# Adding the first expert layer's results in the scatter itself, and splitting the start of the second block into two halves of tokens

**Trace summary.** How to read it: one execution, slowest core, us unless ns; L and a number is a source line. 1 busy time by engine, 2 the same in 40 slices (tenths; PEclk the granted TensorE clock), 3 DMA queues, 4 the chain that set the end, 5 groups by cost and what they waited for, 6 DMA issues and landing times.

```text
span 530.2 us, 7894 instructions
## 1 busy us (share of the span) xinstructions
PE 466.5 (88%) x2275; PEld 309.8 (58%) x2275; DVE 288.3 (54%) x916; ACT 184.0 (35%) x424; POOL 146.1 (28%) x163
## 2 busy tenths in 40 slices
PE   1991899999999999999999999999856799999960
PEld 1360566676666666666666666666535345788840
DVE  8695354555444555454554545443289557735535
ACT  2650122224334334333333343343422264124420
POOL 5003232322232223232322323211100000776550
PEclk9996899999999999999999999999969799999995
DMA  8889595334442344143244111100172710333227
GB/s 225 257 198 159 147 288 172 98 99 145 138 143 70 108 145 145 38 149 105 63 145 145 42 36 37 42 20 24 57 275 70 244 40 1 105 104 91 80 80 238
DMA packets 24871, 63.19 MB, mean 119 GB/s; under 512 B 5120, under 2 KB 11648, under 8 KB 24768
## 3 DMA queue, kind: packets, MB, share of 16 engines
q1 hardware_dynamic: 17632, 44.07, 27.8%
q0 software_dynamic: 6720, 18.36, 11.5%
q10 hardware_dynamic: 480, 0.26, 0.2%
HBM read 45.51 MB, written 12.98 MB: 110 GB/s over the span
## 4 chain that ended last, share of the span: by engine, by line
PE 79%; DVE 14%; DMA 3%; issue 2%; ACT 1%; POOL 0%; SPq 0%; DVEq 0%; POOLq 0%; ACTq 0%
PE ps L1297 27%; PE ps L1317 16%; DVE acc L942 4%; PE ps L1308 4%; PE ps L1180 4%; PE ps L1336 4%; PE ps L1369 4%; PE ps L1357 3%; PE ps L1421 3%; PE ps L1284 2%; PE ps L1194 2%; DMA xg<-m0x,m0ids 2%; PE ps L1127 2%; PE ps L1117 1%; PE ps L1413 1%
## 5 line engine op out<-in xcount | busy, mean ns | idle before, releaser
L1297 PE MATMUL ps<-m0wug,xgT 128*128 x376 | 159.7, 547 | 0.7 <-ACT xgT L601 0.7
L992 DVE CUSTOM_DVE_ANT_0 xT<-ps,mask_qk 128x128 f32<-128x128 f32 (+3 forms) x128 | 62.2, 486 | 87.5 <-PE ps L1336 87.4
L571 POOL DMA_INDIRECT m0y<-vf,m0dest x47 | 49.3, 1049 | 183.5 <-DVE vf L985 183.5
L708 ACT ACTIVATE pT<-ps 128x512 f32<-128x512 f32 (+3 forms) x128 | 56.0, 442 | 120.9 <-PE ps L1357 120.8
L1317 PE MATMUL ps<-m0wd,hT 112*128 x376 | 90.1, 382 | 0.0
L1297 PEld LDWEIGHTS ps<-m0wug,xgT 128*128 128x128 f32 x376 | 65.9, 192 | 39.9 <-issue 39.2
L1317 PEld LDWEIGHTS ps<-m0wd,hT 112*128 112x128 f32 x376 | 68.9, 190 | 13.5 <-issue 5.1
L557 POOL DMA_INDIRECT xg<-m0x,m0ids x47 | 45.5, 969 | 93.7 <-PE ps L1284 58.2
L686 ACT COPY hT<-ps 112x512 f32<-112x512 f32 x47 | 27.5, 585 | 50.6 <-PE ps L1308 50.0
L985 DVE COPY vf<-ps 128x256 f32<-128x256 f32 x47 | 20.0, 425 | 44.3 <-PE ps L1317 44.3
L557 POOL DMA_INDIRECT later<-m1x,m1ids x23 | 21.8, 948 | 75.8 <-DVE m1ids L910 69.1
(11 more groups left out here) (245 smaller groups left out, 631.9 us busy)
## 6 DMA issues: line engine op xcount, KB each, us to landing
m0wug<-in_wug SPq DMA_DIRECT2D x16, 896.0 KB, 4.9
m0wd<-in_wd SPq DMA_DIRECT2D x16, 448.0 KB, 6.1
m0wug<-m0y SPq DMA_DIRECT2D x8, 512.0 KB, 4.4
qa<-q_parts SPq DMA_DIRECT2D x24, 128.0 KB, 3.1
m0wug<-in_wug SPq DMA_DIRECT2D x1, 2048.0 KB, 9.5
pT<-m1y SPq DMA_DIRECT2D x8, 256.0 KB, 4.6
acc<-in_x SPq DMA_DIRECT2D x2, 512.0 KB, 4.2
qa<-kup SPq DMA_DIRECT2D x2, 512.0 KB, 8.3
```

Of the source, the lines that this page charges most:

```text
L571: pool.indirect_dma_start(out=m.y_dram, out_offset=bass.IndirectOffsetOnAxis(ap=m.dest[:, n:n + 1], axis=0), in_=ysb[:, n % YBUF, :], in_o ...
L708: nc.scalar.activation(pT[:, kb % 2, j, kb * P:S], ps[:, 1 + n % 2, kb * P:S], ACT.Exp).then_inc(p_sb, 1)
L992: nc.vector.tensor_tensor_reduce(xT[:, 0, 0:L], ps[:, 0, 0:L], mask_qk[:, S - L:S], 1.0, NEG, ALU.add, ALU.max, rowmax[:, g, i:i + 1]).the ...
L1297: last = mm_(ps[:, bank, 0:m.H], xgT[:, t % 2, c, :], m.wug[:, bass.ds(slot, 1), c, part, :].rearrange("p a n -> p (a n)"), start=c == 0, ...
```

**Starting point.**

- median of 3 runs: 532.7 us (530.93 to 534.33)
- profiled execution, its own time: 531.95 us
- its span: 530.2 us
- mean granted TensorE clock: 0.956 of full speed
- PE, DVE, ACT, POOL busy: 88%, 54%, 35%, 28% of the span
- chain that ended last: PE 79%, DVE 14%, DMA 3%
- operation of `combine` (L942) in that chain: 4% of the span

**Computes.**

```python
xn = _layernorm(x)                                  # block 0
x = x + attention0(xn) + moe0(xn)                   # 16 heads, 4 kv heads, causal softmax;
                                                    # 16 experts, top 4, hidden 448, weights = softmax(top 4)
xn = _layernorm(x)                                  # block 1
x = x + linear_attention1(xn) + moe1(xn)            # elu+1 features, 16 heads;
                                                    # 8 experts, top 2, hidden 128, and one shared expert
```

**Change tried.** The scatter of block 0 now accumulates (`compute_op=ALU.add`) straight into one row per token in DRAM, which starts as a copy of `x`. Results are weighted when they leave PSUM, by weights that a second indirect DMA per tile gathers from DRAM (128 single floats). Each scatter waits until the one before it has landed, and the four result buffers stay. The sums come back as 1 MB in four loads into `acc`. `combine` is gone from block 0. The output of attention for the first 512 tokens is transposed and projected among the last attention steps. Additions, statistics, scaling, transposes, queries and keys of block 1 go by halves of 512 tokens, the first half's right behind attention's last step. Block 1's weights are loaded as soon as the last down projection of block 0 is done. Gathers of block 1 are waited for in fives in place of fours.

```diff
@@ the steps
-    added = 0
-    for n, slot in enumerate(left):
-        items += slot
-        due = max(0, n - 12) * m.NT // (len(left) - 13)
-        items += [("add", t) for t in range(added, due)]
+    beside = {2: [("turn_first",)], 8: [("project_first",)]}
+    for n, slot in enumerate(left):
+        items += beside.get(n, []) + slot
@@ sync
+            def sums_back():
+                sp.wait_ge(m0.y_out[0], 16 * m0.tiles)
+                for i in range(NT // 2):
+                    sp.dma_start(acc[:, 2 * i:2 * i + 2, :],
+                                 m0.y_dram[2 * i * P:(2 * i + 2) * P, :].rearrange("(t p) c -> p t c", p=P)).then_inc(m0.back[i], 16)
...
+            sp.wait_ge(m0.weighed, 1)
+            sp.dma_start(m0.w_dram.rearrange("(t p k) o -> p t (k o)", p=P, k=m0.K), m0.weight[:, :, 0:m0.K]).then_inc(m0.w_stored, 16)
...
+            sp.dma_start(m0.y_dram[0:NTOK, :].rearrange("(t p) c -> p t c", p=P), acc[:]).then_inc(m0.x_kept, 16)
...
-            results_back(m0)
-
-            for t in range(NT):
-                wait_added(sp, m0, t)
+            sums_back()
+            sp.wait_ge(m0.y_ps, m0.tiles + 1)
             sp.dma_start(ws_ug, a["ws_ug"]).then_inc(ws_in, 16)
@@ gpsimd
+                    if m is m0 and t < m.tiles:
+                        if t >= XBUF:
+                            pool.wait_ge(m.y_sb, t - XBUF + 1)
+                        gather_weights(t)
...
+                    if m is m0:
+                        if n == 0:
+                            pool.wait_ge(m.x_kept, 32)
+                        else:
+                            pool.wait_ge(m.y_out[0], 16 * n)
+                        pool.indirect_dma_start(out=m.y_dram, out_offset=to, in_=ysb[:, n % YBUF, :], in_offset=None,
+                                                compute_op=ALU.add).then_inc(m.y_out[0], 16)
@@ vector
                     dve.wait_ge(m.y_ps, t + 2)
-                    at_least(dve, m.y_out[t % YBUF], 16 * (t // YBUF))
-                    nc.vector.tensor_copy(ysb[:, t % YBUF, :], ps[:, 6, 0:D]).then_inc(m.y_sb, 1)
+                    at_least(dve, m.y_out[0], 16 * (t - YBUF + 1))
+                    dve.wait_ge(m.w_got[t % XBUF], 16 * (t // XBUF + 1))
+                    nc.vector.tensor_scalar(ysb[:, t % YBUF, :], ps[:, 6, 0:D], m.w_row[:, t:t + 1], None, ALU.mult).then_inc(m.y_sb, 1)
...
-                elif kind == "add":
-                    combine(m, which[0])
+                elif kind == "turn_first":
+                    for c in range(CC):
+                        dve.wait_ge(ot_ps, c + 1)
+                        nc.vector.tensor_copy(xT[:, c, 0:S], ps[:, 4 + c, :]).then_inc(ot_sb, 1)
+
+            add_and_measure(0)
+            add_and_measure(1)
+            root(1, slice(0, TPS))
+            scale(slice(0, TPS))
+            evacuate_xT(1, 0)
+            add_and_measure(2)
+            add_and_measure(3)
+            dve.wait_ge(ot_ps, 2 * CC)
+            root(2, slice(TPS, NT))
+            scale(slice(TPS, NT))
...
+            query_features(0)
+            query_features(1)
+            key_features(0)
+            evacuate_xT(1, 1)
+            key_features(1)
+            turn_logits(m1)
+            key_features(2)
             choose(m1)
@@ tensor
+                elif kind == "turn_first":
+                    pe.wait_ge(o_norm, G // NB)
+                    pe.wait_ge(m0.ga_sb, m0.tiles)
+                    pe.wait_ge(m0.h_sb, m0.tiles)
+                    turn_output(0)
+                elif kind == "project_first":
+                    pe.wait_ge(w_in1, 64)
+                    pe.wait_ge(m0.hT_sb, m0.tiles)
+                    pe.wait_ge(m0.y_sb, m0.tiles)
+                    project_output(0)
...
+            pe.wait_ge(ot_sb, CC)
+            turn_output(1)
+            project_output(1)
...
+            pe.wait_ge(wo_add, 2)
+            transpose_x(1, 0)
+            pe.wait_ge(xT_act, 3)
+            pe.wait_ge(xT_dve, 3)
+            query_block(0)
+            query_block(1)
+            key_block(0)
+            key_block(1)
+            transpose_x(1, 1)
+            pe.wait_ge(wo_add, NT // 2)
+            logits(m1, 1, 0)
+            logits(m1, 1, 1)
```

More of the change, by code:

```diff
@@ L67, in landing @@
         return t, 16
-    four = (t - EARLY) // 4
-    return EARLY + four, 16 * min(4, m.tiles - EARLY - 4 * four)
+    five = (t - EARLY) // 5
+    return EARLY + five, 16 * min(5, m.tiles - EARLY - 5 * five)
 def at_least(eng, sem, value):
@@ L307, in build @@
             m.x_dram = nc.dram_tensor(t + "x", [NTOK, D], F32, kind="Internal").ap()
[L308 to L312, removed]
+            m.y_dram = nc.dram_tensor(t + "y", [NTOK + P if m is m0 else m.K * NTOK + m.tiles * P, D], F32, kind="Internal").ap()
+            if m is m0:
+                m.w_dram = nc.dram_tensor(t + "w", [m.K * NTOK, 1], F32, kind="Internal").ap()
+                m.w_at = sb(t + "w_at", [P, m.tiles], U32)
+                m.w_row = sb(t + "w_row", [P, m.tiles])
+                m.weighed, m.w_stored, m.x_kept = sem(t + "weighed"), sem(t + "w_stored"), sem(t + "x_kept")
+                m.w_got = [sem(t + f"w_got{i}") for i in range(XBUF)]
+            if m is m1:
+                m.z = pT[:].rearrange("p a j n -> p (a j n)")[:, 0:NT * m.K * D].rearrange("p (t k c) -> p t k c", t=NT, k=m.K)
             m.w_loaded = sem(t + "w_loaded")
@@ L326, in build @@
             if m is m1:
-                m.early_in = [sem(f"early_in{i}") for i in range(EARLY + -(-(m1.tiles - EARLY) // 4))]
+                m.early_in = [sem(f"early_in{i}") for i in range(EARLY + -(-(m1.tiles - EARLY) // 5))]
             if m is m0:
@@ L341, in build @@
             m.y_sb = sem(t + "y_sb")
-            m.y_out = [sem(t + f"y_out{i}") for i in range(YBUF)]
-            m.back = [sem(t + f"back{i}") for i in range(NT)]
-            m.added = sem(t + "added")
+            m.y_out = [sem(t + f"y_out{i}") for i in range(1 if m is m0 else YBUF)]
+            m.back = [sem(t + f"back{i}") for i in range(NT // 2 if m is m0 else NT)]
+            if m is m1:
+                m.added = sem(t + "added")
         x_in = [sem(f"x_in{i}") for i in range(NB)]
@@ L402, in build @@
         WO1_BANKS = (7, 2, 0, 1)
+        XT_BANKS = (((0, 2), (1, 3)), ((6, 7), (6, 7)))
+        WO_BANKS = (6, 7, 1, 2)
+        Q1_BANKS = (0, 3, 6, 7)
+        K1_BANKS = (4, 5, 0, 5, 0, 3, 1, 2)
+        LOGITS_BANKS = ((5, 6), (1, 2))
+        FEATURES = ([("q", 0), ("q", 1)] + [("k", t) for t in range(TPS)] + [("q", 2), ("q", 3)]
+                    + [("k", t) for t in range(TPS, NT)])
+        made_at = {x: n + 1 for n, x in enumerate(FEATURES)}
         Q_BANKS = (5, 6, 1, 2)
@@ L434, in results_back @@
                 for t in range(NT):
[L435 to L437 removed]
+                    sp.dma_start(m.z[:, t], rows_of[t]).then_inc(m.back[t], 16)
             def other_experts(m):
@@ L521, in _ @@
             for m in (m0, m1):
-                pool.iota(m.spare[:, 0, :], [[P, m.tiles]], base=m.K * NTOK + 1, channel_multiplier=1,
+                pool.iota(m.spare[:, 0, :], [[P if m is m1 else 0, m.tiles]], base=m.K * NTOK + 1 if m is m1 else NTOK,
+                          channel_multiplier=1,
                           allow_small_or_imprecise_dtypes=True).then_inc(const, 1)
@@ L559, in gather, with gather_weights @@
                         in_offset=bass.IndirectOffsetOnAxis(ap=m.ids[:, n:n + 1], axis=0)).then_inc(landed, 16)
+                def gather_weights(n):
+                    pool.indirect_dma_start(
+                        out=m.w_row[:, n:n + 1], out_offset=None, in_=m.w_dram,
+                        in_offset=bass.IndirectOffsetOnAxis(ap=m.w_at[:, n:n + 1], axis=0)).then_inc(m.w_got[n % XBUF], 16)
                 for n in range(ahead):
@@ L580, in _, with sqrt_var, evacuate_xT @@
         def _(act):
-            def sqrt_var(n):
+            def sqrt_var(n, tiles):
                 act.wait_ge(var_ready, n + 1)
[L583 to L588, removed]
+                nc.scalar.activation(rstd[:, 1, tiles], rstd[:, 0, tiles], ACT.Sqrt).then_inc(std_ready, 1)
+            def evacuate_xT(n, half):
+                act.wait_ge(xT_ps, NT * n + TPS * (half + 1))
+                nc.scalar.copy(xT[:, 0, half * S:(half + 1) * S], ps[:, XT_BANKS[n][half][0], :]).then_inc(xT_act, 1)
             def turn_logits(m, n):
                 act.wait_ge(turned_ps, 2 * n + 1)
-                nc.scalar.copy(turned[0:m.E, 0:S], ps[0:m.E, 6, :]).then_inc(turned_act, 1)
+                nc.scalar.copy(turned[0:m.E, 0:S], ps[0:m.E, LOGITS_BANKS[n][0], :]).then_inc(turned_act, 1)
             def route_exp(m):
@@ L714, in _ @@
                     nc.scalar.copy(oT[:, g % 2, :], ps[:, 3, :]).then_inc(o_sb, 1)
[L716 to L723, removed]
+            for c in range(CC):
+                act.wait_ge(ot_ps, CC + c + 1)
+                nc.scalar.copy(xT[:, c, S:2 * S], ps[:, 4 + c, :]).then_inc(ot_sb, 1)
```

(113 more changed lines are left out.)

143 lines of the change are left out of this document (68 added, 75 removed).

**Estimate beforehand.** TensorE was taken to bound expert tiles and attention, VectorE the chain between blocks. Gains of about 6, 10 and 3 us, less about 1 and 3 us, made 15 to 16 us net: 517 us, range 508 to 530.

**Effect.** New time over old: 0.983, so faster.

The changed kernel takes 523.54 us (median of 4 runs, 521.27 to 523.88), the kernel before 531.83 us (median of 4, 530.93 to 534.33). The ratio is 0.983, with a 95% interval of 0.981 to 0.986: shorter by 8.3 us, or 1.7%, with the interval clear of 1. The span of the profiled execution fell from 530.2 to 522.1 us.

What follows compares the result with a forecast made beforehand.

Steps and rivals of the forecast that it cites:

- the price in block 1: After block 1's start, VectorE also adds, measures and scales the second half while TensorE waits: about 3 us given back.
- The loop of expert tiles stays TensorE's: Block 0's expert tiles: a serial scatter of about 5 us plus some addition stays below the 6.8 us tile period.
- The rival: Expert tile loop: accumulating scatters landing in about 7 us pace it, adding 55 us, about 572; slower by over 1%: 0.14.
- Combining among the last attention steps: Attention's last steps before block 1: removing the combining there takes about 6 us out of the chain.
- Twenty combining operations behind attention's output: Between attention's last output and block 1: removing 20 VectorE operations of 0.50 us gains 10 us.
- The first half's turning and projecting put among attention's steps: Attention's last steps: two PSUM copies put among them cost about 1 us.
- About 3 us from additions, statistics and root by halves: Before the first scaled tile: of the remaining 8 us, about 3 us move behind the first half's transposes.

**Why the prediction held in its range and missed the size.**

Forecast: 517 us, 508 to 530, by a net gain of 15 to 16 us. Measured: 523.5 us, a gain of 8.3 us, a little over half. That the time lies within a range of 22 us does not bear out the sum: three of its terms were 3 to 7 us too good, and one, the price in block 1, was 4 us too bad. That they cancelled in part is luck.

**The main cause of the outcome.** Combining, VectorE's adding of the expert results with their weights, was the last thing to end between the blocks, and taking it away gained time; but TensorE's turning and projecting of attention's output had run beneath it, and now stands in the chain. With combining and its read-back alone left out of the kernel before, the time fell by 5.5 us (ratio 0.990, 0.986 to 0.994), not by the 16 us that the forecast took for it, and VectorE then waited 6.40 us for the projection. In the kernel before, VectorE had no idle time there, and the projection had ended 3.4 us before the last addition that needs it: it had been hidden. (With half of the projection left out of the kernel before, the time did not change either, ratio 0.999, 0.997 to 1.002; but the other half ran at a lower clock there and ended only 0.6 us earlier, so this run alone would not show it.)

In the traces, from the last expert tile's result to block 1's first transposes, the 8.4 us between the two kernels come out as 2.6 us before attention's output and 3.0 behind it from the combining, 3.4 from the work by halves, and 0.6 lost by putting half of the projection among the attention steps. The work by halves was not run alone. Its share is the difference between two kernels that both have no combining and the whole projection behind attention, and they differ in the scatter too.

**The loop of expert tiles stays TensorE's: right.** From the first gathered tile to the last result the loop took 326.3 us before and 326.8 after. The forecast had about 5 us and some addition for a serial accumulating scatter, against a period of 6.8; it was 1.6 us of issue and 3.9 us of landing in the median. (The 7.9 us that it read as a scatter's longest landing belong to a load of the read-back; of the scatters alone it was 7.6.) With plain scatters on four semaphores the loop took 327.3 us, and the kernel 521.9 us, 1.7 us less, with intervals that overlap. The rival, a loop paced by scatters at 572 us, did not occur.

**Combining among the last attention steps, priced at about 6 us: wrong.** The step took every combining operation in the chain for lost time. Most of them filled time in which VectorE would have waited anyway. Without combining, attention's output came 0.8 us earlier after the last expert tile; in the changed kernel with the whole projection behind attention, which has no combining either, 2.6 us earlier (14.0 against 16.6 us). In the first of these TensorE also ran slower for a while (granted clock 0.73 from 380 to 385 us, and eight value matmuls in 1.94 us, 1.07 in the kernel before), so the larger figure is the better one. The chain of waits names the engine that was last, not what would have been last without it.

**Twenty combining operations behind attention's output, priced at 10 us: wrong, the largest miss.** The projection took over. From attention's output to block 1's transposes it was 19.5 us before and 16.5 us with combining left out: 3.0 us less, not 10.

**The first half's turning and projecting put among attention's steps, priced at about 1 us: wrong.** Only the two PSUM copies were priced. TensorE's 1.0 us of transposes and 3.6 us of projection were put at nothing, though the attention steps wait for TensorE too. With them moved behind attention, its output came 4.0 us earlier and the total did not change (523.00 against 523.54 us). In the changed kernel attention's output came 1.4 us later than before, not 5 us earlier.

**About 3 us from additions, statistics and root by halves: about right.** From attention's output to the transposes it was 16.5 us with combining alone left out, and 13.1 us in the changed kernel with the whole projection behind attention: 3.4 us less, though TensorE took 9.5 us for the projection there (5.74 and 3.72) and 7.17 in the other. In the changed kernel itself it was 9.7 us, since half of the projection had been moved ahead of attention's output, where it cost 4.0 us.

**About 3 us given back in block 1, where VectorE must also add, measure and scale the second half: not seen as a loss.** From the transposes to the end the kernel took 114.6 us after and 115.9 before. The clock had its part in that. Before, TensorE came to its 16 transposes after 7.61 us of idle time, at a granted clock of 0.74 from 414.3 to 423.0 us, and they took 3.65 us and the router's 8 matmuls 4.05; after, two times 8 transposes took 1.04 us each, and the router's matmuls 3.60. That is 2.0 us, so of the 3 us given back an estimate from these rows leaves about 0.7.

**What was not in the prediction at all: the clock.** In the changed kernel TensorE was busy for 4.59 of the 8.4 us that end with attention's output. In the 2.7 us after that the granted clock was 0.50, the lower of its two levels (1.2 GHz), and the second projection took 6.53 us where the first had taken 3.62 at 2.4 GHz. With seven matmuls that nothing uses put into the idle time, the clock stayed at 1.00, the projection took 3.72 us, and the kernel took 518.5 us (ratio to before 0.974, 0.971 to 0.977). That is near the forecast, but not for the forecast's reasons. The kernel before had the lower clock at the same place (0.51 from 388 to 395.4 us), but beneath the combining, where nothing waited for TensorE. The Trainium skill, "TensorE: Matmul & The Clock Gate", section "What's actually happening", says that "the default state is throttled, and activity releases the throttle"; the two lengths of one projection, 6.53 and 3.62 us, agree.

**What to carry to other kernels.**

Before you count an operation's time in the chain as a gain, look at what the other engines do beneath it: what runs hidden there and must still be done comes out as the next limit. Here 16 us of chain were worth 5.5 us. Work moved into an earlier stage is free only where nothing on the chain waits behind it: here 4.6 us of TensorE's work put among the attention steps held attention's output back by 4.0 us. And where TensorE waits in many short pieces ahead of a dense stretch, look at the granted clock there before you price that stretch, and try giving the engine something to do.

**What the runs showed of the hardware that was not expected.**

- Low clock after short waits: no single idle time of TensorE ahead of the drop in the changed kernel was longer than 1.1 us, but together they made 3.8 of 8.4 us (busy for 4.59), and behind them the granted clock was 0.50. With the idle time filled in part (busy for 6.86 of 8.0 us) it stayed at 1.00.
- Taking slow work away can hand the low clock to the next work. With the second projection (6.5 us) left out, the two query blocks behind it took 6.75 us in place of 3.67, and the kernel gained 1.3 us by the medians, with intervals that overlap. With half of the projection left out of the kernel before, the other half took 6.23 us, where the whole had taken 7.17.
- An indirect scatter of 128 rows of 1 KB that accumulates in DRAM took 1.62 us of GpSimd to issue against 0.98 for a plain one, and landed 3.9 us later against 2.6 in the median, 8.2 against 7.6 at most. The Trainium skill, "DMA: Bandwidth & Descriptors", section "Rules for kernel authors", says that an accumulating DMA beside another access of the same bytes must wait for the earlier one's semaphore. The kernel does so, and no run here shows what happens without it; the wait itself cost the loop nothing that can be measured.
